# Half of a residual's sum moved from GpSimd to VectorE, and GpSimd's additions moved ahead of a power

## What was changed

GpSimd now makes two pair sums for each batch, rows 0+1 and rows 2+3, and signals after each; it no longer adds the two sums. VectorE adds both to x_sb, in two operations. VectorE's parts of the old batch's stats (n - 5) are placed between these adds, and the new batch's three stats operations follow in a row. On GpSimd, add_pairs(n + 1) moves from behind the new batch's pool_rstd to ahead of it.

```diff
                 if live(n, 0):
-                    dve.wait_ge(f_sum_ready, n + 1)
+                    dve.wait_ge(f_sum_ready, 2 * n + 2)
                     hold(dve)
-                    nc.vector.tensor_tensor(x_sb[:, n, :], g_y[:, u % GB, 0, :], x_sb[:, n, :],
+                    count.did(nc.vector.tensor_tensor(x_sb[:, n, :], g_y[:, u % GB, 0, :], x_sb[:, n, :], ALU.add))
+                if live(n, 5) and live(n, 0):
+                    count.sync(dve, but=1)
+                    stats_part(dve, count, n - 5, 1)
+                if live(n, 0):
+                    count.sync(dve, but=1 if live(n, 5) else 0)
+                    nc.vector.tensor_tensor(x_sb[:, n, :], g_y[:, u % GB, 2, :], x_sb[:, n, :],
                                             ALU.add).then_inc(y_used, 1)
                 if live(n, 5) and live(n, 0):
                     count.sync(dve)
-                    stats_part(dve, count, n - 5, 1)
+                    stats_part(dve, count, n - 5, 2)
                 if live(n, 0):
                     dve.wait_ge(y_used, n + 1)
                     await_count(dve, collect_stats, n)
-                    stats_part(dve, count, n, 0, collect_stats, 1)
-                if live(n, 5) and live(n, 0):
-                    count.sync(dve, but=1)
-                    stats_part(dve, count, n - 5, 2)
-                if live(n, 0):
-                    for part in (1, 2):
-                        count.sync(dve)
-                        stats_part(dve, count, n, part, collect_stats, 1)
+                    stats(dve, count, n, collect_stats, 1)
...
         def shift_gpsimd(pool, done, rdone, cross1):
-            count = pool_chain
-
             def add_pairs(b):
                 pool.wait_ge(y_in[b % GB], 16 * (b // GB + 1))
                 hold(pool)
                 for k in (0, 2):
-                    count.did(nc.gpsimd.tensor_tensor(g_y[:, b % GB, k, :], g_y[:, b % GB, k, :],
-                                                      g_y[:, b % GB, k + 1, :], ALU.add))
-                count.sync(pool)
-                nc.gpsimd.tensor_tensor(g_y[:, b % GB, 0, :], g_y[:, b % GB, 0, :], g_y[:, b % GB, 2, :],
-                                        ALU.add).then_inc(f_sum_ready, 1)
+                    nc.gpsimd.tensor_tensor(g_y[:, b % GB, k, :], g_y[:, b % GB, k, :], g_y[:, b % GB, k + 1, :],
+                                            ALU.add).then_inc(f_sum_ready, 1)
...
                 if live(n, 5):
                     pool_rstd(pool, n - 5, rdone)
+                if n + 1 < NB:
+                    add_pairs(n + 1)
                 if live(n, 0):
                     pool_rstd(pool, n, 0, collect_stats, collect_rstd)
-                if n + 1 < NB:
-                    add_pairs(n + 1)
```

## The program it belongs to

```python
# end of layer 0: out = sum of the 4 picked experts' rows of each token; x = x + out
h = _layernorm(x)                                  # (x - mean) / sqrt(var + eps)
shift_len = max(1, int(T * SHIFT_FRAC))            # 64
x_cat = jnp.roll(h, -shift_len, axis=1)
g = jax.nn.sigmoid(gate)
x_shift = jnp.einsum('btd,ed->bte', x_cat, W_shift) * g + h * (1.0 - g)
x_norm = (x_shift - mu) * jax.lax.rsqrt(var + LN_EPS) * ln_gamma + ln_beta
k, v = x_norm @ W_key.T, x_norm @ W_value.T
wkv = jnp.exp(-u * jax.nn.sigmoid(k)) * v
state = state * w + wkv                            # scan over the tokens
output = states @ W_output.T                       # x = x + output
```

## Baseline

| | |
|---|---|
| time, median of 3 | 914.68 us |
| profiled execution, its time / its span | 914.68 us / 912.8 us |
| TensorE busy | 786.1 us (86%) |
| VectorE busy | 578.0 us (63%) |
| ScalarE busy | 400.5 us (44%) |
| GpSimd busy | 367.6 us (40%) |
| shift stage, first to last reciprocal root of f_mom (L1940) | 557.1 to 632.9 us |

### Its profile

One profiled execution on the slowest core, in us unless ns is written; L12 is line 12 of the kernel. 1 busy time (PEld: TensorE's weight loads), 2 busy tenths in 40 slices (PEclk: granted clock), 3 DMA queues, 4 the chain that ended last, 5 costly groups with the idle time before them and its releaser, 6 DMA issues. The chain is left out here.

```text
span 912.8 us, 21846 instructions
## 1 busy us (share of the span) xinstructions
PE 786.1 (86%) x7619; PEld 493.5 (54%) x7619; DVE 578.0 (63%) x1796; ACT 400.5 (44%) x1067; POOL 367.6 (40%) x496
## 2 busy tenths in 40 slices
PE   1899999888899999988949957998999999889980
PEld 0566666654555555554536635664455555458860
DVE  5878888835445577757716756886555665565554
ACT  1344444321466666652103322443587876214440
POOL 4100001103112323676753546785344465633550
PEclk9989999989899999988978976998799999789995
DMA  4990000001555000240016948320111111124437
GB/s 159 425 408 14 3 2 3 2 2 54 166 217 201 26 25 26 69 137 6 4 32 175 303 148 291 102 88 1 36 37 36 31 54 42 70 81 131 147 114 276
DMA packets 71499, 94.49 MB, mean 104 GB/s; under 512 B 12183, under 2 KB 62513, under 8 KB 70240
## 3 DMA queue, kind: packets, MB, share of 16 engines
q1 hardware_dynamic: 63376, 82.10, 27.4%
q0 software_dynamic: 8016, 11.00, 3.6%
HBM read 50.03 MB, written 52.77 MB: 113 GB/s over the span
## 5 line engine op out<-in xcount | busy, mean ns | idle before, releaser
L912 ACT ACTIVATE c_e<-bank 128x512 f32<-128x512 f32 x256 | 132.1, 603 | 71.3 <-PE bank L830 49.5
L984 DVE TENSOR_REDUCE c_max<-bank 128x2 f32<-128x512 f32 x128 | 83.1, 683 | 68.6 <-PE bank L807 68.5
L446 POOL TENSOR_TENSOR rstd<-moments,minus_half 128x1 f32<-128x1 f32 x80 | 47.8, 602 | 193.3 <-DVE moments L440 193.2
L783 PE MATMUL bank<-c_e,c_vT 128*32 128x256 f32 x1024 | 70.2, 393 | 5.8 <-DVE c_att L972 5.7
L1583 POOL DMA_INDIRECT xp_dram<-both,m_slot x64 | 64.1, 1002 | 20.7 <-issue 19.5
L783 PE MATMUL bank<-c_e,const 128*32 128x256 f32 x1024 | 69.2, 388 | 0.0
L1091 POOL TENSOR_TENSOR c_q<-c_qm,c_mx 128x512 f32<-128x512 f32 x16 | 20.3, 1268 | 111.8 <-ACT c_mx L934 111.8
L830 PE MATMUL bank<-c_q,c_k 32*128 32x256 f32 x512 | 58.4, 414 | 4.4 <-DVE c_max L984 4.0
L2266 POOL DMA_INDIRECT back_dram<-c_e,t_to x39 | 38.0, 973 | 41.2 <-DVE t_to L2220 29.6
L591 ACT ACTIVATE a_pT<-bank 76x512 f32<-76x512 f32 x64 | 32.7, 591 | 49.1 <-PE bank L518 49.1
L783 PEld LDWEIGHTS bank<-c_e,c_vT 128*32 128x32 f32 x1024 | 27.5, 110 | 43.1 <-issue 31.9
(11 more groups left out here) (298 smaller groups left out, 1834.2 us busy)
## 6 DMA issues: line engine op xcount, KB each, us to landing
xp_dram<-c_e SPq DMA_DIRECT2D x8, 2048.0 KB, 23.0
both<-back_dram SPq DMA_DIRECT2D x24, 512.0 KB, 4.1
back_dram<-both SPq DMA_DIRECT2D x16, 512.0 KB, 4.4
wgu<-in_W_gu SPq DMA_DIRECT2D x32, 256.0 KB, 3.9
d_x<-xp_dram SPq DMA_DIRECT2D x39, 128.5 KB, 2.1
c_vT_in<-in_contextT SPq DMA_DIRECT2D x32, 128.0 KB
wdn<-in_W_down SPq DMA_DIRECT2D x32, 128.0 KB, 4.7
xp_dram<-both SPq DMA_DIRECT2D x5, 536.0 KB, 4.8
```

The source lines that it names most:

```text
L446: nc.gpsimd.tensor_tensor(rstd[:, bass.ds(b, 1)], moments[:, b, 1:2], minus_half[:, 0:1], ALU.pow).then_inc(ready or rstd_ready, 1)
L783: mm = nc.tensor.matmul(bank[32 * j:32 * j + 32, pv, den * D:den * D + D], w, c_e[:, b % 2, par, j, half * D:half * D + D], start=(par == ...
L912: nc.scalar.activation(c_e[:, b % 2, par, j, :], bank[:, banks[j], :], ACT.Exp, scale=scale).then_inc(cross["e_ready"], 1)
L984: nc.vector.tensor_reduce(c_max[:, t % 2, 0, :, at:at + 1], bank[:, ring0(t, 8 * par + j), :].rearrange("p (a m) -> p a m", a=2), AX.X, AL ...
```

## A guess before measuring

The prediction took the VectorE-GpSimd ring in the shift stage's steps as the bound: 914.7 us, +11 for about ten steady steps, -3 at the start, so +8, written as 922.5 us, 8 times in 10 between 916 and 929.

## Measured

Change in run time: +0.75%.

With the change the kernel takes 918.49 us (median of 12 runs, 913.97 to 922.69); the kernel before, run beside it, takes 912.33 us (12 runs). The ratio is 1.0075, with a 95% interval of 1.0055 to 1.0094: slower by 6.2 us. Each ratio in this document is the estimate that goes with its interval and need not equal the quotient of the two medians, which is 1.0067 here. The profiled execution has a span of 917.2 us (912.8 before).

What follows compares the result with a forecast made beforehand.

Steps and rivals of the forecast that it cites:

- the ring: Shift stage, steady step: h_all, 2.4 us VectorE work to f_mom, GpSimd's power 0.99, two rstd powers 1.07, h_all; 4.9 us.
- one link too many: GpSimd's power after f_mom, 0.99 us, counted on the steady step's closing path from h_all to h_all.
- Three small terms: Steady step: some 0.35 us return from h_all, pair additions 1.46 us, old row's rstd ending at about 585.4.
- The extra add fits under the pair additions: Steady step: VectorE's added 0.40 us add was to be covered by GpSimd's pair additions.
- The gain at the start: Shift stage's first two or three steps: pairs added during VectorE's wait, about 1 us shorter each, -3 us.
- as far as the loads and TensorE let them: Limit named on the first two or three steps becoming about 1 us shorter each; no size given.
- The two terms that were too large: Shift stage: about ten steps (batches 5 to 14) paying 1.1 us each, +11 us; first steps -3 us.
- VectorE's work gets shorter when GpSimd is idle: Steady step: h_all took 0.80 us while GpSimd added, 412 ns at its shortest; some 0.35 us return.
- The strongest way to the other side: Steady ring hidden behind faster VectorE work, early gain spread over five steps: 911 us; chance of faster 0.07.
- The other risk that the prediction named: A longer TensorE pause in each step could lower its clock and cost more; no size or separate chance given.

## Review

### Why the prediction was right, and where its terms were off

The main cause is where GpSimd's two pair additions stand. They were moved ahead of the new batch's reciprocal root, which the next normalised row waits for, and so they lie on the ring of waits between VectorE and GpSimd that sets the length of a step (from the start of one normalised row to the next). The steady step grew from 4.97 to 5.75 us and the kernel from 912.3 to 918.5 us (ratio 1.0075). With the additions moved back behind the root, and VectorE's second add kept, the step was 5.25 us and the ratio 1.0031 (interval 1.0001 to 1.0061, which touches the change's 1.0055 to 1.0094; the step is the clearer witness); with the additions left in their new place but cut to 8 of 256 columns the step was 4.85 us, below that of before. VectorE's second add has the smaller share: cut to 8 columns it gave back 0.22 us of the step. Made without the new order on GpSimd it cost 0.28 us, together with the new order of VectorE's statistics, which no run tried alone.

**The forecast of slower, 922.5 us (916 to 929).** Measured were 918.5 us. The forecast set out from the three times known of the kernel before, median 914.7 us; in the later runs that kernel took 912.3. Its change was +8 us, which makes 922.7 and was written as 922.5; the measured one is +6.2.

**The ring was read rightly where the additions stand, with one link too many.** The prediction said that the additions are off the ring as long as they stand behind the roots, where GpSimd waited 0.40 us for VectorE anyway, and come onto it in their new place. The trace after shows the new row's moments done at 585.49 us and their root starting at 586.12, right behind the additions. With all three additions moved ahead and nothing else changed, the step was 6.65 us and the kernel took 929.8 us: the third addition, 0.7 us long, came into the step as well. TensorE's granted clock averaged 0.91 in part of that run, and the steps there were no longer than at 1.00.

The link too many is GpSimd's root for the second normalisation (0.99 us), which the prediction counted on the ring. Before the change it ended at 584.59 us and GpSimd then waited 0.29 us, until VectorE had the moments of the old batch (584.80); with the change it waited 0.20 us for them. So the ring runs over VectorE, from the start of the normalised row to the old batch's moments, and then over GpSimd's two roots, with the pair additions between them after the change. The root for the second normalisation came onto it only in the kernel whose second add was cut to 8 columns, where that wait was gone. This did not falsify the sum, which was made from the starts and ends of the rows.

**The step was mis-sized: 6.0 us forecast, 5.75 measured, +0.78 a step where +1.1 was forecast.** The forecast called the step before 4.9 us; from 581.01 to 585.98 it is 4.97, so its own sum is nearer 6.1. Three small terms were on the high side. From the start of the normalised row to the variance of the second normalisation (f_mom) it took 1.91 us, against 2.39 before, so 0.48 us came back where 0.35 was forecast. The two pair additions took 1.36 us from start to the next root's start (584.76 to 586.12); the forecast had put in 1.46, their duration before the change (it is 1.40 with it). And the old row's root started 1.19 us behind the start of the root of f_mom (583.05 to 584.24), not 1.28. That is 0.13 + 0.10 + 0.09 = 0.32 us a step. From the sixth normalised row to the sixteenth this makes 7.5 us where the forecast had 11.

**"The extra add fits under the pair additions" failed in part.** The add itself does run while GpSimd is busy, but one thing behind it in VectorE's program, the old batch's moments, is awaited by GpSimd before it starts the additions. With the add cut to 8 columns the step fell from 5.75 to 5.53 us. It was right that the add isn't the sum of the loss: without the new order the step was 0.28 us longer than before (5.25 against 4.97).

**The gain at the start was 1.0 us, not 3.** The forecast took each of the first two or three steps to be about 1 us shorter. Up to the sixth normalised row the starts moved, each against the one before, by +0.50, -0.60, +0.80, -1.10, -0.56 and -0.06 us, the first counted from GpSimd's first addition. In the first step VectorE's adds met GpSimd's additions for the next batch and took 0.86 and 0.83 us, where the one add had taken 0.42. In the third, VectorE waited 1.08 us for TensorE, with its adds behind that wait. The forecast had named the limit ("as far as the loads and TensorE let them") and put no price on it. The two terms that were too large have opposite signs, so the sum came out closer (8 against 6.2) than either (11 against 7.5, 3 against 1.0); that closeness is luck. The two measured terms come from one trace of each kernel, in which 2.2 us were won back behind the sixteenth normalised row; the medians do not say where their 6.2 us lie.

**VectorE's work gets shorter when GpSimd is idle, as forecast, and that was not enough.** The normalised row took 0.41 us instead of 0.80. The strongest way to the other side was that this hides the longer ring; it gave back 0.48 us a step where the additions had put 1.36 on it (1.36 - 0.48, less 0.09 for the earlier root of the old row, is the step's +0.79). The other risk that the prediction named did not come in the steady steps: TensorE's longer pauses cost no clock there, granted 1.00 (the 2.4 GHz level) from 576 to 616 us in both kernels, at 39.0 and 33.9 us busy of 40.

Open is the value of the new order in the first steps alone. With the split everywhere and the new order in steps 0 to 4 only, the trace was 1.6 us shorter than with the old order throughout, from the first addition to the last normalised row, but the times (ratios 1.0044 and 1.0031, intervals 0.7% and 0.6% wide) do not tell the two apart. Open too is the time of the kernel with pair additions of 8 columns: from the first addition to the last normalised row it was 4.3 us shorter than before the change, and its median time was level with it (910.0 against 910.3 us).

### What to carry to other kernels

When two engines pass work back and forth, write the ring down first: which short instruction does the other engine wait for, and what stands ahead of it in the same program? A bulk operation placed ahead of a short awaited one comes onto the ring in every step, even though its engine has less to do in all: GpSimd's busy time fell from about 4.2 to 3.4 us a step (33.8 and 23.9 us in windows of 40) while the step grew. Here 1.36 us of additions came onto the ring, and 0.57 us were won back elsewhere on it. Moving an addition to another engine has a price there too, and what it delays (here the moments of another batch) may matter more than its own duration.

### What the runs showed of the hardware

Three VectorE instructions took two times as long or more when GpSimd was adding in SBUF: the normalised row (one SBUF tensor read, SBUF written) 0.41 us alone and 0.80 us beside the additions, the add of the experts' rows to x (two SBUF tensors read) 0.43 and 0.86 us, and the 128x2 moments 0.16 and 0.52 us. The second normalisation's row f_z, which reads PSUM, took 0.53 to 0.54 us beside GpSimd's additions in the changed kernel (585.42, with GpSimd adding until 586.1) and as long before, without them. An add with one input in PSUM took 0.41 us beside the additions, as in this line of the kernel before (GpSimd adding from 585.91 to 587.37), and 0.41 us without them in the changed kernel (at 581.28):

```profile
586.71 0.41 DVE L1854 TENSOR_TENSOR x_sb<-bank,x_sb 128x256 f32<-128x256 f32 x1
```

The Trainium skill, GPSIMD Engine Reference, section Specifications, says that GpSimd shares its SBUF interfaces with VectorE and contends with VectorE instructions that have two SBUF inputs or run in a 2-port mode; the adds and the moments are of the first kind, and the trace agrees (0.86 us against 0.43).

GpSimd's 128x1 root f_rstd took 0.99 us in every steady step of all the kernels, 0.55 to 0.68 us in the first four steps that have it and 0.55 us in the last two. It was 0.99 us with one VectorE add beside it, with two, and with one cut short, so the second add isn't the reason. VectorE's first add of the experts' rows ran beside every root of 0.99 us, but also beside the one at 573.53 us before the change, which took 0.55; the cause was not isolated.

In the steady steps that slowing of VectorE by GpSimd's additions did not make the change slow. It lengthened the steps of the kernel before, whose normalised row took 0.80 us on the ring; with the change the row took 0.41 us, and the instruction that met the additions (the new row's moments, 0.52 us) ended 0.63 us before GpSimd was ready for it. In the first steps it did cost: VectorE's adds took 0.83 to 0.94 us there.
